# A graph network with experts: where 12 of 32 weight pieces are split

### What is the reference?

```python
xn = _layernorm(x)                                  # x: 6250 x 256, float32
# graph network: gather 106250 edges, add, relu, sum by node, then two products
h = (xn + agg) @ W1 + b1                            # 256 -> 512
h = relu(batchnorm(h)) @ W2 + b2                    # 512 -> 256, the "second product"
x = x + graph_norms(h) ... + attention(xn)
# 8 experts, top 2 of each token, hidden size 682
h1 = einsum('nc,ehc->neh', flat, w1); h3 = einsum('nc,ehc->neh', flat, w3)
y = einsum('neh,ech->nec', silu(h1) * h3, w2)
out = einsum('ne,nec->nc', gates, y)
```

### What does the change do?

All 32 pieces are split in the second product and stored to DRAM. Dispatch loads the parts of all 8 experts from DRAM, and its raw loads, its high parts on ScalarE and its low parts on GpSimd are gone.

```diff
@@ gnn_mlp_stage
     TURNS = range(0, NC - 2)
-    HERE = FROM_DRAM * (WL // PC)
+    HERE = PIECES
 
     def pieces_at(c):
@@ dispatch_stage
-    NRAW = 3
-    RAW = [sb(f"late_raw_weights{m}", [128, PC], F32, st) for m in range(NRAW)]
-    LATE = range(FROM_DRAM * (WL // PC), PIECES)
-    EARLY_HIGH = 4
...
         @block.sync
         def _(sp):
-            for i, n in enumerate(LATE):
-                if i >= NRAW:
-                    sp.wait_ge(wt_lo, i - NRAW + 1)
-                at = n % 2 * PC
-                sp.dma_start(RAW[i % NRAW][:, :], A["L0_ffn_w"][n // 2, :, at:at + PC]).then_inc(raw_in[i % NRAW], 16)
-                if i % 2 == 1 and i // 2 < FROM_DRAM:
-                    sp.dma_start(W[:, i // 2, :, :], k.w_d[:, i // 2, :, :]).then_inc(w_in, 16)
-            sp.wait_ge(w_in, 16 * FROM_DRAM)
+            for e in range(NX):
+                sp.dma_start(W[:, e, :, :], k.w_d[:, e, :, :]).then_inc(w_in, 16)
+            sp.wait_ge(w_in, 16 * NX)
...
-            for i, n in enumerate(LATE):
-                e, at = n // 4, n % 4 * PC
-                pool.wait_ge(wt_hi, i + 1)
-                pool.tensor_scalar(RAW[i % NRAW][:, :], RAW[i % NRAW][:, :], SW, None, ALU.mult)
-                pool.drain()
-                pool.tensor_tensor(W[:, e, 1, at:at + PC], RAW[i % NRAW][:, :], W[:, e, 0, at:at + PC], ALU.subtract).then_inc(wt_lo, 1)
...
-            for i in range(EARLY_HIGH):
-                high(i, LATE[i])
...
-            for i in range(EARLY_HIGH, len(LATE)):
-                high(i, LATE[i])
```

More of the change, by code:

```diff
@@ L52 @@
 NPAIR = -(-N // PAIR)
-FROM_DRAM = 5
 ROW = C + 4
@@ L1621, in dispatch_stage @@
     slot, slot_empty = T("token_of_slot", [128, SLOTS]), T("slot_empty", [128, SLOTS])
-    NRAW = 3
-    RAW = [sb(f"late_raw_weights{m}", [128, PC], F32, st) for m in range(NRAW)]
-    LATE = range(FROM_DRAM * (WL // PC), PIECES)
-    EARLY_HIGH = 4
-    raw_in = [sem(f"late_raw_weights_in{m}") for m in range(NRAW)]
-    wt_hi, wt_lo = sem("late_weights_high"), sem("late_weights_low")
     w_in = sem("expert_weights_in")
```

### What did one profiled run look like?

One profiled execution on the slowest core, in us unless ns is written; L12 is line 12 of the kernel. 1 busy time (PEld: TensorE's weight loads), 2 busy tenths in 40 slices (PEclk: granted clock), 3 DMA queues, 4 the chain that ended last, 5 costly groups with the idle time before them and its releaser, 6 DMA issues. The chain is left out here.

```text
span 2104.2 us, 32909 instructions
## 1 busy us (share of the span) xinstructions
PE 1721.3 (82%) x9918; PEld 1373.4 (65%) x9919; DVE 1188.4 (56%) x2702; ACT 798.4 (38%) x1588; POOL 1220.5 (58%) x1145
## 2 busy tenths in 40 slices
PE   4467777777768998999998796615999999999996
PEld 3355555555555666766665676614888888888885
DVE  7455555555554666666665576697545454444443
ACT  5133333333323433433333674320444444444443
POOL 1777777777777777777774002492344444545443
PEclk8688888888879999999999996657999999999998
DMA  8666666666667676776673577680132222223232
GB/s 290 208 212 226 218 217 209 217 219 217 220 205 231 225 231 200 249 230 225 223 230 122 190 250 215 227 266 13 35 50 43 48 43 47 46 45 48 43 50 32
DMA packets 136432, 342.59 MB, mean 163 GB/s; under 512 B 31306, under 2 KB 77545, under 8 KB 122395
## 3 DMA queue, kind: packets, MB, share of 16 engines
q0 software_dynamic: 66240, 156.59, 27.9%
q1 hardware_dynamic: 63852, 184.93, 25.7%
q10 hardware_dynamic: 6255, 0.10, 0.2%
HBM read 290.54 MB, written 51.00 MB: 162 GB/s over the span
## 5 line engine op out<-in xcount | busy, mean ns | idle before, releaser
L215 POOL DMA_INDIRECT gathered<-xn_rows,src_table x832 | 826.9, 994 | 261.2 <-issue 252.7
L943 PE MATMUL bank<-edge_attr,dst_select 128*128 128x256 f32 x1664 | 477.8, 452 | 188.4 <-DVE node_sum L739 139.1
L943 PEld LDWEIGHTS bank<-edge_attr,dst_select 128*128 128x128 f32 x1664 | 374.2, 230 | 290.8 <-ACT edge_attr L838 140.8
L727 DVE TENSOR_TENSOR edge_attr<-gathered,edge_attr 128x512 f32<-128x512 f32 x416 | 261.2, 690 | 428.4 <-DMA gathered<-xn_rows,src_table 424.4
L838 ACT ACTIVATE edge_attr<-edge_attr 128x2048 f32<-128x2048 f32 x104 | 198.7, 1910 | 680.7 <-DVE edge_attr L727 680.7
L1947 PE MATMUL bank<-rowsT_parts,expert_weights 128*128 128x256 f16 x3498 | 401.2, 273 | 10.0 <-issue 6.2
L1947 PEld LDWEIGHTS bank<-rowsT_parts,expert_weights 128*128 x3498 | 339.8, 98 | 58.1 <-issue 18.0
L1908 POOL DMA_INDIRECT out<-expert_out,output_row_of_slot x106 | 180.3, 1701 | 295.9 <-ACTq L2006 250.1
L2053 DVE SCALAR_TENSOR_TENSOR gated<-bank,silu 128x512 f32<-128x512 f32 x212 | 118.5, 559 | 180.0 <-ACT silu L1992 168.7
L1960 PE MATMUL bank<-expert_weights,gated_parts 128*128 x1802 | 205.4, 273 | 0.3 <-DVE gated_parts L2061 0.3
L1960 PEld LDWEIGHTS bank<-expert_weights,gated_parts 128*128 128x128 f16 x1802 | 176.2, 98 | 21.0 <-issue 0.5
(11 more groups left out here) (298 smaller groups left out, 2103.7 us busy)
## 6 DMA issues: line engine op xcount, KB each, us to landing
edge_attr<-in_edge_attr SPq DMA_DIRECT2D x104, 1024.0 KB, 5.4
gathered<-xn_rows,src_table POOLq DMA_INDIRECT x832
raw_weights<-in_L_ffn_w SPq DMA_DIRECT2D x20, 544.0 KB, 4.7
expert_weight_parts<-weight_parts SPq DMA_DIRECT2D x20, 544.0 KB, 3.1
expert_weights<-expert_weight_parts SPq DMA_DIRECT2D x5, 2176.0 KB, 10.7
late_raw_weights<-in_L_ffn_w SPq DMA_DIRECT2D x12, 544.0 KB, 5.9
rows_in<-xn_rows SPq DMA_DIRECT2D x16, 384.0 KB
rows_in<-in_x SPq DMA_DIRECT2D x16, 384.0 KB
```

The costliest lines, as they stand in the source:

```text
L215: pool.indirect_dma_start(out=rows[:, e, :], out_offset=None, in_=k.xn_d[:, :], in_offset=bass.IndirectOffsetOnAxis(ap=k.src[:, b, e:e + 1 ...
L727: last = dve.tensor_tensor(ea[:, e:e + ADDED, :], ga[:, e:e + ADDED, :], ea[:, e:e + ADDED, :], ALU.add)
L943: last = pe.matmul(WINP[j % 2][:, 0:C], SEL[j % 3][:, e, :], EA[j % 3][:, e, :], start=e == 0, stop=e == EK - 1)
```

### How fast was the old version?

| | before |
|---|---|
| median of 3 runs | 2102.78 us (2098.34 to 2103.66) |
| profiled execution, its span | 2105.91 us, 2104.2 us |
| TensorE busy, whole span | 1721.3 us (82%) |
| VectorE, ScalarE, GpSimd busy | 1188.4, 798.4, 1220.5 us |
| second product: first activation to last | 1166.3 to 1257.3 us |
| dispatch: first to last VectorE operation | 1355.0 to 1461.2 us |
| raw weights loaded in the second product | 20 x 544 KB, 4.7 us from issue to landing |
| their parts stored there | 20 x 544 KB, 3.1 us |
| parts loaded in dispatch | 5 x 2176 KB, 10.7 us |
| raw weights loaded in dispatch | 12 x 544 KB, 5.9 us |

### What was expected?

It took the second product to become DMA-bound and VectorE's chain to set dispatch. +30 - 36 + 2 = -4 us, with 2 us taken back for lost clock, gave -2 us: 2101 us, range 2086 to 2118.

### Did it help?

Slower: a run takes 0.56% more time than it did.

The changed kernel takes 2113.21 us (median of 8 runs, 2108.55 to 2122.2); the kernel before takes 2103.18 us over its 8 runs (2098.34 to 2107.31). The ratio is 1.0056, 95% interval 1.0041 to 1.0071. The forecast was 2101 us.

The account below looks back on a forecast made before the run.

Parts of the forecast that it names:

- the product stage was called bound by DMA: Second product: 32 pieces turn it from TensorE-bound to DMA-bound, 4.7 us of transfer for each 3.46 us pair.
- 3.4 us a piece: Second product: least transfer time to load and store one piece, 1.114 MB at 330 GB/s.
- 3.55 us a piece: Second product: assumed pace with 32 pieces, from 3.4 us of transfer and only three buffers.
- +30 was forecast: Second product: last piece moves from 1252.4 to near 1282 us, +30 us, bounds +24 to +40.
- this very wait: Second product: a buffer comes free only after VectorE has copied that pair's product out; 0.15 us a piece added.
- The strongest way to slower: Second product: gaps lower TensorE's clock, three buffers set 4.3 us a piece; stage +54 us, kernel about 2122 us.
- The lost clock: Product stage: gaps cost TensorE some clock, taking back 2 us.
- The dispatch stage: Dispatch: VectorE's chain, slow while GpSimd computes low parts of 12 pieces, shortens by 36 us, bounds -32 to -38.
- the small operations: Dispatch, VectorE between 1355 and 1401 us: shrink to the size of quick neighbours, saving about 20 us.
- five groups of column selections: Dispatch, VectorE: with GpSimd idle they shrink by 16 us together; five selections take 1.34 us, not 4.81.
- The loads in dispatch bound nothing: Dispatch: 17.8 MB take 54 us at 330 GB/s, the shortened chain about 70 us, so weights should not end it.
- The 2 us set for selections that meet TensorE at half clock: Dispatch: selections meeting TensorE at half clock can cost 1 or 2 us; 2 us entered in the sum.

### Why was the prediction wrong?

- **The main cause.** The changed kernel is 10 us slower (2113.21 against 2103.18 us) because three buffers go round too slowly for 32 weight pieces in the second product: that stage grew from 105.1 to 148.4 us, more than dispatch won (35.6 us). With six buffers in place of three, and nothing else different, it takes 106.8 us and the kernel 2069.18 us, 31.2 us less than the kernel before on the same chip. A buffer came back late in large part because VectorE, in program order, first waited for the pair's product and copied it before it took the piece's low part; with that order turned alone and three buffers kept, the kernel took 2085.2 us (-15.2). Six buffers in the old order gave 16 us more than that, so the order alone is not the whole of it.
- **Step that failed: the product stage was called bound by DMA.** The prediction took DMA at 97% busy and 330 GB/s as the transfer limit, 3.4 us a piece, and gave the buffers almost no price. It was no limit: with six buffers the same loads and stores ran at 411 GB/s over 40 us, 2.75 us a piece. In the changed kernel DMA moved just 277 GB/s at a share of 0.81 (1200 to 1240 us), and no engine was full, so the stage was bound by no resource but by the round trip of a buffer. The Trainium skill, page "Perfetto Trace Analysis", section "Identifying the Most-Contended Engine", advises to judge DMA by how much of the HBM bandwidth is used and not by occupancy, which it calls misleading with 16 engines. These runs agree: a share of 0.97 went with 330 GB/s, 1.04 with 411, and in the kernel with six buffers 0.95 with 242 (1184 to 1188 us).
- **Term that was mis-sized: 3.55 us a piece.** Measured: 4.10 us a piece ((1293.98 - 1166.83) / 31), and +43.3 us for the stage where +30 was forecast with bounds of 24 to 40. The round can be read in the trace: high part begun at 1220.28, low part not before 1226.16 because the product came at 1224.71, next load landed at 1232.46, 12.2 us for three buffers. The prediction named this very wait but added only 0.15 us for it, and no row of the kernel before stood behind that figure. Against the 2.75 us that six buffers need, the wait was 1.35 us a piece. That the forecast came no farther off is partly luck: a transfer time 0.65 us too long made up for half of a wait 1.2 us too short. The strongest way to slower that it gave, buffers and not transfers setting the pace, at 4.3 us a piece and 2122 us, was the right mechanism, somewhat too dear.
- **The lost clock.** The prediction gave 2 us to TensorE's clock in a stage with gaps. The granted clock was 0.87 from 1200 to 1240 us, and the matmuls' busy time in the stage rose by 16 us (89.1 to 105.2). Part of this lay on the buffers' round: in the round shown, the pair's product took 5.45 us from its first matmul, with a granted clock of 0.50 from 1222 to 1224 us, after TensorE had been idle for 2.49 us; the next pair's took 3.45 us. How much of the 43 us is the clock's own was not separated. An estimate from the busy times: if each added microsecond of matmul held the stage up once, it is 16 us at most, and of the 25 us that the turned order gained it is 9 us at most (105.2 to 96.3). With six buffers the clock was 1.00 there, the matmuls took 89.2 us, and TensorE waited 15.0 us for activations in place of 40.8; that the gaps brought the lower clock was not tested by itself.
- **The dispatch stage was right in mechanism and size.** The prediction laid VectorE's slow operations in dispatch to GpSimd's work beside them. Forecast -36 us, of them 20 for the small operations and 16 for five groups of column selections; traced -35.6, with 19.1 and 16.4. The kernel before with only GpSimd's arithmetic taken out of dispatch, all its transfers kept, took 2065.17 us, 35.2 us less, and VectorE's chain 70.7 us, the same as in the changed kernel. The traces show a held VectorE instruction: a cast of 8 elements took 2.07 us and ended with GpSimd's subtraction, while 125x400 reductions in the same stretch kept their 0.57 us. The Trainium skill, page "SBUF — State Buffer", section "Who interferes with whom", describes an exclusive lock on a port pair that the two engines share: copies, casts and `tensor_scalar` operations that can use both ports block, reductions never do on trn2. The durations here agree with that; the ports themselves are not seen in a trace. A 125x400 operation on two tiles was held as well, 2.46 us in place of 0.58.
- **The loads in dispatch bound nothing**, as forecast: 17.83 MB were in 25.6 us before the chain ended. The 2 us set for selections that meet TensorE at half clock were not there: the one wait of 0.59 us, at a granted clock of 0.50, stands in the kernel before as well.
- **The sum.** +43.3 - 35.6 and small differences elsewhere give the 3.7 us between the two traced spans. The medians differ by 10.0 us, as the traced run before was 2.7 us over its median and the changed kernel's 3.5 us under. The kernel with 32 pieces in the second product and the old dispatch was +49.4 us timed and +41.5 us by traced span; its traced run was 2.3 us under its median, and the trace of the kernel before (2105.91 us) 5.5 us over the 2100.41 us that this kernel took beside it, which is the whole gap. The two halves taken alone, +49.4 and -35.2 us, make +14.2, and the changed kernel was +10.0 beside the kernel before at another time; the 4 us are open, but the kernel before alone differed by 2.8 us between these times, and the changed kernel's runs range over 14 us.

### What carries over to other kernels?

When more work is given to a ring of buffers, walk one buffer around it first: load, first use, everything that stands ahead of the last use in its engine's program order, store, next load; divide by the number of buffers, and compare that with the pace that is needed. A high DMA busy share is no sign of a ceiling; look for the highest GB/s that the same traffic has anywhere in the trace. Keep large elementwise work off GpSimd while VectorE runs a chain of small copies, casts and scalar operations, since here some of them lasted as long as the GpSimd instruction that they met.

### What did the runs show of the hardware that was not expected?

- The same 544 KB loads and stores ran at 330 GB/s with a busy share of 0.97 over 4 us in the kernel before, and at 411 GB/s with 1.04 over 40 us with six buffers. A load then took longer from issue to landing, a median of 8.2 us against 4.7 us, at the higher rate.
- The eight loads of 2176 KB in dispatch, issued together, ran at up to 468 GB/s. The 97.7 KB written as 6250 rows of four words, issued at 1408.4 us beside them, were still under way when the loads were in: DMA shows a share of 0.35 at 5 GB/s from 1440 to 1460 us, and of 0.02 from 1452 to 1456 us. So these rows took some 44 us and ended some 13 us before VectorE's chain, which ended at 1465.9 us. They were not what the stage waited for:

```profile
1440.00:1460.00 20.00, 13.89 (x104) 12.10 (x103) 20.00 (x62) 0.00 (x0) 0.00 (x0) 1.00 0.35 5
```
